# A graph network's degrees from a column of ones in the node table instead of a path of their own

**Profile.** How to read it: one execution, slowest core, us unless ns; L and a number is a source line. 1 busy time by engine, 2 the same in 40 slices (tenths; PEclk the granted TensorE clock), 3 DMA queues, 4 the chain that set the end, 5 groups by cost and what they waited for, 6 DMA issues and landing times.

```text
span 2093.6 us, 64350 instructions
## 1 busy us (share of the span) xinstructions
PE 1688.8 (81%) x23108; PEld 1330.4 (64%) x23108; DVE 1426.1 (68%) x4064; ACT 843.3 (40%) x2162; POOL 1491.1 (71%) x1585
## 2 busy tenths in 40 slices
PE   4886666777778789788888898889988889999796
PEld 3554445555556566666666776667767767787685
DVE  7896565767658676687666686675867657677344
ACT  4563343434435334344443344333533334344112
POOL 6777777777777777777777777777777777777500
PEclk8898888888879888899889899998999999999898
DMA  5444434443334554454344454453444444454793
GB/s 129 147 152 146 145 106 127 137 134 126 100 114 137 155 156 126 147 159 147 109 134 143 115 151 151 149 158 117 123 133 138 124 124 131 149 163 141 248 349 121
DMA packets 189953, 301.58 MB, mean 144 GB/s; under 512 B 65458, under 2 KB 121703, under 8 KB 183499
## 3 DMA queue, kind: packets, MB, share of 16 engines
q1 hardware_dynamic: 94564, 170.32, 23.5%
q10 hardware_dynamic: 45095, 75.90, 11.7%
q0 software_dynamic: 49984, 51.28, 11.2%
HBM read 188.03 MB, written 109.32 MB: 142 GB/s over the span
## 4 chain that ended last, share of the span: by engine, by line
PE 43%; POOL 24%; issue 18%; DVE 5%; DMA 5%; ACT 3%; ACTq 1%; DVEq 1%; SPq 0%; POOLq 0%
POOL gathered_rows L727 24%; PE coefs_ps L1243 5%; PE types_ps L1142 5%; PE dense_ps L1142 4%; PE node_ps L1142 4%; PE sums_ps L1142 4%; PE coefs_ps L1210 3%; DMA gathered_rows<-in_x,idx 3%; PE coefs_ps L1259 3%; PE sums_ps L1176 2%; PE sums_ps L1161 2%; ACT room L946 2%; PE coefs_ps L1128 1%; DVE first_room L1706 1%; PE sums_ps L1221 1%
## 5 line engine op out<-in xcount | busy, mean ns | idle before, releaser
L727 POOL DMA_INDIRECT gathered_rows<-in_x,idx x1559 | 1474.4, 946 | 481.7 <-issue 457.1
L1706 DVE TENSOR_TENSOR first_room<-first_room,dve_ps 128x1024 bf16<-128x1024 bf16 x585 | 364.6, 676 | 0.0
L946 ACT COPY room<-dense_ps 128x294 f32 x390 | 168.8, 433 | 450.3 <-PE dense_ps L1142 408.3
L1161 PE MATMUL sums_ps<-gathered_rows,chunk_factors 128*32 128x64 f32 x3118 | 97.6, 251 | 299.4 <-issue 169.1
L1701 DVE TENSOR_TENSOR first_room<-dve_ps,first_room 128x2352 bf16<-128x2352 f16 (+1 forms) x195 | 280.5, 1438 | 0.0
L1142 PE MATMUL dense_ps<-first_room 128*128 128x294 bf16 x1170 | 243.3, 321 | 28.8 <-DVE first_room L1706 28.7
L1161 PEld LDWEIGHTS sums_ps<-gathered_rows,chunk_factors 128*32 128x32 f32 x3118 | 62.3, 123 | 312.7 <-issue 172.6
L1142 PE MATMUL types_ps<-first_room 128*128 128x294 bf16 x1170 | 247.4, 324 | 0.0
L1142 PE MATMUL sums_ps<-first_room 128*128 128x294 bf16 (+1 forms) x1170 | 246.5, 323 | 0.0
L1142 PE MATMUL node_ps<-first_room 128*128 128x294 bf16 x1170 | 233.6, 310 | 0.0
L1730 DVE TENSOR_TENSOR dve_ps<-coefs_ps,edges 128x40 f32<-128x40 f32 x196 | 39.3, 200 | 284.4 <-PE coefs_ps L1128 276.9
(11 more groups left out here) (290 smaller groups left out, 2883.2 us busy)
## 6 DMA issues: line engine op xcount, KB each, us to landing
acc_room<-block_table ACTq DMA_DIRECT2D x183, 374.5 KB
block_table<-room SPq DMA_DIRECT2D x11, 2621.5 KB
type_rows<-in_edge_type SPq DMA_DIRECT2D x260, 96.0 KB
gathered_rows<-in_x,idx POOLq DMA_INDIRECT x1559
first_room<-block_table SPq DMA_DIRECT2D x61, 374.5 KB, 6.0
block_table<-room SPq DMA_DIRECT2D x9, 2247.0 KB
block_table<-room SPq DMA_DIRECT2D x9, 1872.5 KB
block_table<-room SPq DMA_DIRECT2D x10, 1498.0 KB
```

What stands on the lines that cost most here:

```text
L727: pool.indirect_dma_start(gathered_rows[:, s, j, 0:D], None, rows, bass.IndirectOffsetOnAxis(ap=idx[:, s, j:j + 1], axis=0)).then_inc(rows ...
L946: nc.scalar.copy(blocks_out[:, h % 2, :, bass.ds(offset, nodes)], dense_ps[j % 4][:, 0:nodes * TILES].rearrange("p (w h) -> p h w", h=TILE ...
L1161: last = nc.tensor.matmul(parts_ps[lane:lane + LANE, D * k:D * k + D], chunk_factors[:, q, c, :], rows, start=True, stop=True)
L1706: last = nc.vector.tensor_tensor(lo_hot[:, w, q0:q1, :, :], lo_hot[:, 2, q0:q1, :, :], part_of_weights(w), ALU.mult)
```

**Timings so far.**

| | before |
|---|---|
| time, median of 3 runs | 2098.12 us (2097.75 to 2104.63) |
| profiled execution: time / span | 2095.42 us / 2093.6 us |
| TensorE busy | 1688.8 us (81%) |
| GpSimd busy | 1491.1 us (71%) |
| VectorE busy | 1426.1 us (68%) |
| ScalarE busy | 843.3 us (40%) |
| granted TensorE clock, mean | 0.891 |

**Task.**

```python
# layer 0: x1 = layernorm(x + relu(agg + bias))
coeff = w_comp[etype]                                   # 4 bases
msg   = einsum(einsum(x[src], weight), coeff) * edge_weight
agg   = segment_sum(msg, dst)
# layer 1: out = layernorm(x1 + y)
deg     = segment_sum(edge_weight, dst) + 1
deg_inv = where(deg > 0, 1 / deg, 0)
y = segment_sum((deg_inv[dst] * edge_weight) * (x1 @ W)[src], dst) + x1 @ W * deg_inv + b
```

**Modification.**

`x_nodes` gets a 65th column of ones. In layer 1 the kernel multiplies with columns 1 to 64 in place of 0 to 63, so the sum over neighbours has the sum of weights in place of feature 0. A normalised row sums to zero, so feature 0 is minus the sum of the others: `w1_twice` has the rows of W for features 1 to 63 less W's row 0, and a zero row for the ones, and a 65th column picks out the degree. Each batch inverts its degrees when it is taken. The coefficient table loses its fifth column, and the region of the old degree work becomes one more slot for units that are loaded from the table.

```diff
-        x_nodes = sb("x_nodes", [P, TILES, D])
+        x_nodes = sb("x_nodes", [P, TILES, D + 1])
-        slots = [plane[:, k * SLOT:(k + 1) * SLOT] for k in range(1, BATCHES - 1)]
+        slots = [plane[:, k * SLOT:(k + 1) * SLOT] for k in range(BATCHES - 1)]
-        n_early_slots = BATCHES - 2
+        n_early_slots = BATCHES - 1
-                n_open = max(e for e in QUOTA if TURNED_AT[e] + 2 <= step // U)
+                n_open = max(e for e in QUOTA if TURNED_AT[e] + 2 <= step // U) + 1
...
             for h in range(2):
-                sp.dma_start(w1_twice[D * h:D * h + D, :], w1[:, :]).then_inc(params_loaded, 16)
+                sp.dma_start(w1_twice[D * h:D * h + D - 1, 0:D], w1[1:D, :]).then_inc(params_loaded, 16)
+                sp.dma_start(w1_twice[D * h + D - 1:D * h + D, 0:D], w1[0:1, :]).then_inc(params_loaded, 16)
+            sp.dma_start(w1_of_dropped, w1[0:1, :].to_broadcast([P, D])).then_inc(params_loaded, 16)
...
-                pool.wait_ge(bases_spread, 1)
-                nc.gpsimd.iota(deg_iota, pattern=[[1, DEG_WIN]], base=0, channel_multiplier=0,
-                               allow_small_or_imprecise_dtypes=True).then_inc(deg_iota_ready, 1)
...
             def place_parts(step, q, chunks, count):
...
-                nc.tensor.matmul(window_ps[0:chunks * SPREAD, HALF * WIN:HALF * WIN + 1], hit_weights[:, q, 0:chunks * SPREAD],
-                                 ones[:, 0:1], start=True, stop=True)
...
-                    last = nc.tensor.matmul(partial_ps[side:side + D, :], x_nodes[:, t, :], blocks_out[:, h % 2, t, :],
+                    last = nc.tensor.matmul(partial_ps[side:side + D, :], x_nodes[:, t, 1:D + 1], blocks_out[:, h % 2, t, :],
...
-                    last = nc.tensor.matmul(to[side:side + D, :], x_nodes[:, k * BATCH + t, :], unit_tiles[v][:, t, :],
+                    last = nc.tensor.matmul(to[side:side + D, :], x_nodes[:, k * BATCH + t, 1:D + 1], unit_tiles[v][:, t, :],
...
-            def sum_degs(b):
-
-                groups, rows = (1, TAIL * SPREAD) if b == ITERS else (U, CH * SPREAD)
-                pe.wait_ge(degs_spread, b + 1)
-                for v in range(2):
-                    for g in range(groups):
-                        last = nc.tensor.matmul(degs_ps[:, v:v + 1], deg_hot[0:rows, g, v * P:(v + 1) * P],
-                                                deg_of_groups[0:rows, b * U + g:b * U + g + 1], start=(g == 0), stop=(g == groups - 1))
-                last.then_inc(degs_summed, 1)
...
-                    last = nc.tensor.matmul(bank[:, t * D:(t + 1) * D], acc1[:, cols], w1_twice[:, :], start=True, stop=True)
+                    last = nc.tensor.matmul(bank[:, t * (D + 1):(t + 1) * (D + 1)], acc1[:, cols], w1_twice[:, :], start=True, stop=True)
...
+            nc.vector.tensor_tensor(w1_twice[:, 0:D], w1_twice[:, 0:D], w1_of_dropped, ALU.subtract)
+            nc.vector.tensor_tensor(w1_twice[:, D:D + 1], ident[:, D - 1:D], ident[:, P - 1:P], ALU.add)
...
-                nc.vector.tensor_tensor(hit_weights[:, q, 0:rows].rearrange("p (c w) -> p c w", w=SPREAD), chunk_hits[:, 0:chunks, :],
-                                        coef_w[:, 0:chunks, B].unsqueeze(2).to_broadcast(spread),
-                                        ALU.mult).then_inc(hits_weighted, count)
...
-                    if rows:
-                        last = nc.vector.tensor_copy(deg_of_groups[0:rows, bass.ds(g, 1)], sums_ps[s][0:rows, HALF * WIN:HALF * WIN + 1])
...
-            def take_y(b, rows):
+            def take_y(b, bank):
 
                 ts = tiles_of(b)
                 dve.wait_ge(nodes_out, BATCHES + b + 1)
-                nc.vector.tensor_tensor(y_room, rows, inv_deg[:, tiles_of(b)].unsqueeze(2).to_broadcast([P, BATCH, D]), ALU.mult).then_inc(nodes_read, 1)
+                rows = bank[:, 0:BATCH * (D + 1)].rearrange("p (t f) -> p t f", t=BATCH)
+                invert_degs(inv_deg[:, ts], rows[:, :, D], has_deg[:, ts], 3 * b)
+                nc.vector.tensor_tensor(y_room, rows[:, :, 0:D], inv_deg[:, tiles_of(b)].unsqueeze(2).to_broadcast([P, BATCH, D]), ALU.mult).then_inc(nodes_read, 1)
...
-                        if step + 1 in DEGS:
-                            spread_degs(DEGS[step + 1])
...
-                    if u - 1 in LATE_DEGS:
-                        take_degs(LATE_DEGS[u - 1])
-                        if LATE_DEGS[u - 1] == ITERS:
-                            dve.wait_ge(degs_taken, ITERS + 1)
-                            invert_degs(inv_deg[:, :], deg_columns[:, 0:TILES], has_deg, 0)
-                    if u + 2 in LATE_DEGS:
-                        spread_degs(LATE_DEGS[u + 2])
```

More of the change, by code:

```diff
@@ L146 @@
 NORM_AFTER = [n + 6 for n in COMPLETES]
[L149 to L162, removed]
 EPS = 1e-5
 TINY = 1.1754943508222875e-38
-assert max(LATE_DEGS) + 1 < REST_AT + TAKE_AFTER[0] and NORM_AFTER[-1] < len(REST)
+assert NORM_AFTER[-1] < len(REST)
 assert sum(FETCHED_ROWS) == P and len(FETCHED) <= 32 and FETCHED[-1] < ITERS - 1
@@ L204, in gnn_two_layers @@
         ident = sb("ident", [P, P])
-        ones = sb("ones", [P, P + 1])
+        ones = sb("ones", [P, P])
         lo = sb("lo", [P, 2])
@@ L233, in gnn_two_layers @@
         basis_of_row = sb("basis_of_row", [P, 1])
-        node_of_deg = sb("node_of_deg", [P, 1])
-        deg_keys = sb("deg_keys", [P, GROUPS])
+        row_number = sb("row_number", [P, 1])
         tail_local = sb("tail_local", [P, TAIL])
[L237 to L240, removed]
         offsets_room = sb("offsets_room", [65, ITERS * DENSE], i32)
@@ L274, in gnn_two_layers @@
         type_steps = setup_words(P).rearrange("p (c r) -> p c r", r=R)
-        wc_rest = setup_words(4 * (B + 1)).rearrange("p (c b) -> p c b", c=4)
+        wc_rest = setup_words(4 * B).rearrange("p (c b) -> p c b", c=4)
         lo_of, hi_of, first_of, next_of = (setup_words(2 * CH).rearrange("p (h c) -> p h c", h=2) for _ in range(4))
@@ L278, in gnn_two_layers @@
         first_lanes = setup_words(2 * CH * LANE).rearrange("p (h c l) -> p h c l", h=2, l=LANE)
-        first_nodes = setup_words(2 * CH * SPREAD).rearrange("p (h c w) -> p h c w", h=2, w=SPREAD)
+        w1_of_dropped = setup_words(D)
         assert setup_at[0] <= LO_WORDS + NODE_WORDS
@@ L299, in gnn_two_layers @@
         zero = sb("zero", [P, 1])
-        wc_blocks = sb("wc_blocks", [P, 4, B + 1])
-        wc_part = [sb(f"wc_part{w}", [P, 4, B + 1], bf16) for w in range(3)]
+        wc_blocks = sb("wc_blocks", [P, 4, B])
+        wc_part = [sb(f"wc_part{w}", [P, 4, B], bf16) for w in range(3)]
         w0_sb = sb("w0_sb", [P, HALF, D])
         w1_deg = sb("w1_deg", [D + 1, D + 1])
-        w1_twice = sb("w1_twice", [P, D])
+        w1_twice = sb("w1_twice", [P, D + 1])
         bias0_bc = sb("bias0_bc", [P, D])
@@ L345, in gnn_two_layers @@
         for u in range(BEGUN[-1]):
-            freed = (TURNED_AT[slot_of[u] + 1] + 1) * U + 1 if used_last[u] is None else step_of_unit[used_last[u]]
+            freed = (TURNED_AT[slot_of[u]] + 1) * U + 1 if used_last[u] is None else step_of_unit[used_last[u]]
             loads_begun = max(loads_begun, freed + 1, step_of_unit[u] - 2, UNITS[u][0] * U + 3 * U)
@@ L357, in gnn_two_layers @@
         inv_deg = sb("inv_deg", [P, TILES])
+        has_deg = sb("has_deg", [P, TILES])
         types_ps = pb("types_ps", [P, 512])
@@ L368, in gnn_two_layers @@
         key_iota = key_words.bitcast(f16).rearrange("p (v t) -> p v t", t=2)
-        coef_w = dve_ps[:, 420:420 + CH * (B + 1)].rearrange("p (c b) -> p c b", b=B + 1)
+        coef_w = dve_ps[:, 420:420 + CH * B].rearrange("p (c b) -> p c b", b=B)
         w_now_words = dve_ps[:, 460:460 + 3 * DENSE // 2].bitcast(i32)
@@ L483, in gnn_two_layers @@
         tail_summed = sem("tail_summed")
-        deg_keys_taken = sem("deg_keys_taken")
         tail_added = sem("tail_added")
[L486 to L490, removed]
         y_stored = sem("y_stored")
         block = ctx.enter_context(nc.Block())
-        N_PARAMS = 4 + 2 + 1 + 2 + 2
+        N_PARAMS = 4 + 2 + 1 + 5 + 2
         WHOLE = 16 * CH
@@ L557, in load_unit @@
             elif v < n_early_slots:
-                queue.wait_ge(x1_normed, v + 2)
+                queue.wait_ge(x1_normed, v + 1)
             else:
@@ L703, in _ @@
                                     pattern=[[-1, P]], channel_multiplier=1).then_inc(consts_ready, 1)
-            nc.gpsimd.iota(node_of_deg[:, :], pattern=[[0, 1]], base=0, channel_multiplier=1,
+            nc.gpsimd.iota(row_number[:, :], pattern=[[0, 1]], base=0, channel_multiplier=1,
                            allow_small_or_imprecise_dtypes=True).then_inc(row_counted, 1)
@@ L885, in normalise @@
                 t = b * BATCH + v
-                return nc.scalar.activation(nodes[:, t, :], nodes[:, t, :], ACT.Identity,
+                return nc.scalar.activation(nodes[:, t, 0:D], nodes[:, t, 0:D], ACT.Identity,
```

(87 more changed lines are left out.)

64 lines of the change are left out of this document (6 added, 58 removed).

**Effect.** Run time stayed within half a per cent, up by 0.30%.

| | before | after |
|---|---|---|
| time, median (42 runs each, side by side) | 2097.68 us | 2104.65 us |
| ratio to before, 95% interval | | 1.0030 (1.0023 to 1.0037) |
| profiled execution: time / span | 2095.42 / 2093.6 us | 2102.01 / 2099.9 us |
| TensorE busy | 1688.8 us | 1585.3 us |
| VectorE busy | 1426.1 us | 1319.1 us |

What follows compares the result with a forecast made beforehand. The prediction took GpSimd's gathers to bound the kernel until the last one, with about 130 us of TensorE work behind it. Its terms, -0.7 -3.6 +0.8 -1, summed to about -4 us, giving 2,094 us, range 2,087 to 2,101.

Steps and rivals of the forecast that it cites:

- The loop is bound by GpSimd: Until the last gather: 1,559 gathers at 1.25 us, 1,946 us of 2,093.6; work removed from TensorE and VectorE only lengthens waiting.
- The 0.7 us for the iota: In the loop: GpSimd loses one iota, under 1 us, entered in the sum as -0.7 us.
- Three degree sums less behind the loop, 3.6 us: Behind the last gather: three degree sums go, saving 3.6 us of TensorE and 2.3 us of VectorE comparisons.
- One more slot, 1 us gained: Early loads: one more slot saves about 1 us, the copy time of one 374 KB unit.
- the forecast's slower case: Behind the last gather: inversions delay TensorE 7 x 0.8 = 5.6 us, slot's load delays last gather's landing 2 us; 2,102 us.
- VectorE gains about as much as it loses: Behind the last gather: per-batch inversions roughly offset VectorE work removed; only the last batch adds 0.8 us at the end.
- the rival: Behind the last gather: inversions precede VectorE's additions, TensorE waits 5.6 us; with 2 us load delay, 2,102 us; no separate chance.

**Why the prediction was wrong.**

The kernel took 2104.65 us against 2097.68 us before, a ratio of 1.0030 (1.0023 to 1.0037); 2,094 us had been forecast, with 2,087 to 2,101 as the range, and a change within 0.5% as the likeliest case. The main cause of the measured outcome: behind the last gather each of the seven batches of nodes now inverts its degrees itself, four short VectorE operations that TensorE has to wait for, 0.70 us per batch; and after these longer waits TensorE's clock fell, which cost as much again. With the inversions left out (and nothing else of the change undone) the kernel took 2090.79 us; with them put into the kernel before, in place of its single inversion, it took 2109.37 us.

- **The loop is bound by GpSimd: right.** The forecast said that the work taken from TensorE and VectorE in the loop would only lengthen their waiting for gathers. TensorE's busy time fell by 103.5 us, its waiting for gathered rows rose by 111 us, and the last gather began at 1962.48 us after 1962.21. The 0.7 us for the iota that GpSimd no longer does was not seen: the iota took 0.36 us in the kernel before, and the start of the last gather varied by more than that from run to run. A product in this step was slightly off without harm: 1,559 gathers of 1.25 us are 1,949 us and not 1,946.
- **Three degree sums less behind the loop, 3.6 us: right.** The first batch's product with the second layer's weights began 3.79 us earlier, 3.39 us of it these sums.
- **One more slot, 1 us gained: not seen.** With the slots as before the ratio was 1.0038 (1.0025 to 1.0051), not to be told from the change as made. Nor was the 2 us seen that the forecast's slower case put down for this slot's load.
- **"VectorE gains about as much as it loses", so that the inversions count only once, 0.8 us at the very end: this step failed.** The two sums of VectorE work behind the last gather are about equal (some 4.6 us went, 4.8 us came), but they aren't in the same place. What went, the comparisons and the single inversion of all degrees, stood between 1988 and 2004 us, ahead of the first batch, where TensorE was busy all the time and didn't wait for VectorE; the inversions stand between a batch's product and the next addition, where TensorE with its four banks had already waited 1.93 us before. There each of them counts in full: the wait became 2.63 us (with the five such waits together, 7.8 us became 10.3), and the six intervals from one batch's product to the next grew by 0.70 to 0.72 us each in the kernel with TensorE's waits filled, 4.27 us in all. The size of one inversion was well estimated (0.8 us, measured 0.70); the forecast even named this way, 7 x 0.8 us, but as the rival. That the rival's 2,102 us lies near the measured time is partly luck: its 2 us for the slot's load were not found, and the clock was not in it.
- **The clock was left out of the sum.** After the longer waits TensorE's granted clock fell from 1.00 to 0.50 of full speed (2.4 to 1.2 GHz) for some microseconds in three of the stretches of 12 us from 2022 to 2070 us, where the kernel before had 1.00 throughout, and that cost 5.35 us more in the profiled run, 7 to 9 us by the ratios and medians of all runs. With five products whose result nobody uses put into each of five of these waits, and the inversions as they were, the clock stayed at 1.00 and the kernel took 2096.00 us, 0.9996 (0.9987 to 1.0005) of before. The Trainium skill, "TensorE: Matmul & The Clock Gate", Part 1, says that the default state is throttled and that activity releases the throttle; the kernel with the filled waits agrees, since nothing was changed in it but TensorE's activity. Against it stands a fall in the kernel before with inversions per batch, where TensorE was busy for 12.00 of 12.00 us.
- **Why four operations on seven columns cost 0.70 us.** The two that read from SBUF took 0.20 and 0.17 us for 7 elements per partition, and an addition of 448 elements from SBUF took 0.62 us, so most of a short one doesn't depend on its size. The Trainium skill, "VectorE: DVE Perf Modes", in the section on the TRN2 errata, has operations that read from SBUF pay a fixed extra latency per instruction, and the large fixed part agrees. An extra for SBUF in particular isn't seen here, as the two that read from PSUM took 0.16 and 0.15 us.

In sum, by the two profiled spans: -3.79 (degree sums and what else was ahead) + 4.27 (inversions, six intervals) + 5.35 (clock) + 0.47 (from the last product to the end: 0.71 for the seventh inversion, less 0.24 behind the last norm) = +6.30 us, which is 2099.9 - 2093.6.

**What to carry to other kernels.**

When work moves from one place of an in-order engine to another, compare the places and not the two totals: find the waits of the other engines that this engine ends, and charge every microsecond that now stands ahead of such a release once per release. A row that already shows TensorE waiting there (here 7.8 us in five waits, longest 1.9, in the kernel before) says that small operations in that place can come at full price, as they did here. And where TensorE's clock is just held across such a wait, a longer wait can cost as much again in clock; filling it with products whose result nobody uses tells the two costs apart.

**What the runs showed of the hardware that wasn't expected.**

- Between the first and the sixth second-layer product, in the profiles of the two kernels and of the four experiments, TensorE's clock never fell after waits for VectorE of up to 1.93 us. Of the 14 waits of 1.99 to 2.66 us, 11 were followed by a fall within 2 us of their end and 3 were not: in the kernel after it fell behind waits of 2.65, 2.00 and 2.09 us and not behind those of 2.63 and 2.64 us. So the length of a single wait doesn't decide, and the loss differs from one batch to the next within one run. What decides it stays open.
- In the kernel before with inversions per batch the clock was at 0.72 on average over 1992 to 2004 us, with TensorE busy all the time. In the same stretch it was 1.00 in the kernel before.
- Some 5 us of work on VectorE moved the time by 11.8 us when it was put into the kernel before (2097.56 to 2109.37 us), and by 13.9 us when it was taken out of the kernel after (2104.65 to 2090.79 us). More than half of either is not the work itself. Part of either may be chance: in the profiled runs 3.87 us of the first and 1.93 us of the second lie ahead of the first inversion. Filling the waits took back 8.65 us of it (2104.65 to 2096.00 us).
